# Second-layer outputs written in the place of z, on VectorE one turn ahead and ScalarE behind, with eight z places

**Profile.** How to read it: one execution, slowest core, us unless ns; L and a number is a source line. 1 busy time by engine, 2 the same in 40 slices (tenths; PEclk the granted TensorE clock), 3 DMA queues, 4 the chain that set the end, 5 groups by cost and what they waited for, 6 DMA issues and landing times.

```text
span 1475.5 us, 30788 instructions
## 1 busy us (share of the span) xinstructions
PE 1378.4 (93%) x9164; PEld 826.9 (56%) x9164; DVE 1320.8 (90%) x2204; ACT 1186.1 (80%) x1757; POOL 431.0 (29%) x394
## 2 busy tenths in 40 slices
PE   6999999999999999999999999979999999999920
PEld 3666666666666666666666665654444444444410
DVE  5999899989998999899999999968888888999976
ACT  5898888888888888888888877757777776888866
POOL 4544445434543454345434544210000000000000
PEclk9999999999999999999999999999999999999965
DMA  6989888998899889898889899979999997677789
GB/s 195 207 197 226 216 210 199 227 214 211 199 226 214 213 199 225 211 218 199 221 209 224 199 212 245 227 176 340 332 320 332 332 320 290 228 254 259 255 320 391
DMA packets 654373, 357.55 MB, mean 242 GB/s; under 512 B 603520, under 2 KB 604416, under 8 KB 654080
## 3 DMA queue, kind: packets, MB, share of 16 engines
q1 hardware_dynamic: 654336, 357.10, 88.6%
HBM read 122.69 MB, written 83.89 MB: 140 GB/s over the span
## 4 chain that ended last, share of the span: by engine, by line
PE 85%; DVE 7%; DMA 3%; ACT 3%; issue 2%; POOL 0%; SPq 0%; DVEq 0%; ACTq 0%
PE psum L1202 22%; PE psum L1115 20%; PE psum L1026 14%; PE psum L1027 14%; PE psum L1028 14%; DMA out<-zb 2%; PE psum L1072 2%; DVE p L779 1%; DVE p L775 1%; ACT zb L648 1%; DVE zb L1017 1%; ACT p L572 0%; ACT p L544 0%; DVE tp L770 0%; ACT raw L626 0%
## 5 line engine op out<-in xcount | busy, mean ns | idle before, releaser
L1115 PE MATMUL psum<-tp 128*128 128x512 f16 x1536 | 373.8, 379 | 4.8 <-POOL tp L474 4.7
L779 DVE SCALAR_TENSOR_TENSOR p<-p,rden 128x1024 bf16<-128x1024 f32 x255 | 359.5, 1410 | 3.3 <-ACT p L544 2.7
L775 DVE TENSOR_SCALAR_CACHE_REDUCE p<-psum 128x1024 f32<-128x1024 f32 x256 | 312.1, 1219 | 53.5 <-PE psum L1115 49.7
L544 ACT ACTIVATE p<-p,rden 128x1024 f16<-128x1024 f32 x256 | 294.0, 1148 | 72.9 <-DVE rden L758 71.2
L572 ACT ACTIVATE p<-psum,shift 128x1024 f32<-128x1024 f32 x256 | 284.7, 1112 | 74.6 <-DVE p L775 74.1
L1026 PE MATMUL psum<-pT,g 128*128 128x256 f16 x1024 | 279.1, 273 | 7.0 <-issue 3.8
L1028 PE MATMUL psum<-pT,g 128*128 128x256 f16 x1024 | 279.1, 273 | 0.0
L1027 PE MATMUL psum<-pT,g 128*128 128x256 bf16 x1024 | 279.1, 273 | 0.0
L1115 PEld LDWEIGHTS psum<-tp 128*128 128x128 f16 x1536 | 147.5, 98 | 163.7 <-POOL tp L474 4.9
L490 POOL TENSOR_TENSOR y<-y 128x256 f16<-128x256 f32 x127 | 96.7, 761 | 436.5 <-DVE y L721 436.5
L482 POOL TENSOR_TENSOR x<-x 128x512 bf16<-128x512 f32 x126 | 187.0, 1485 | 24.8 <-ACT x L568 24.6
(11 more groups left out here) (151 smaller groups left out, 2279.3 us busy)
## 6 DMA issues: line engine op xcount, KB each, us to landing
xb<-x SPq DMA_DIRECT2D x32, 1024.0 KB, 8.1
z_scratch<-zb SPq DMA_DIRECT2D x32, 1024.0 KB, 10.1
out<-zb SPq DMA_DIRECT2D x64, 512.0 KB, 3.0
x<-x SPq DMA_DIRECT2D x31, 1024.0 KB, 5.8
xb<-z_scratch SPq DMA_DIRECT2D x44, 512.0 KB, 4.8
y_scratch<-y SPq DMA_DIRECT2D x32, 512.0 KB, 3.0
yb<-y_scratch SPq DMA_DIRECT2D x32, 512.0 KB, 5.3
words<-z_scratch SPq DMA_DIRECT2D x17, 512.0 KB, 5.5
```

Of the source, the lines that this page charges most:

```text
L544: eng.activation(p16[:, nt % RING, 0], p32[:, nt % 2], ACT.Copy, scale=rden[:, nt % 2:nt % 2 + 1]).then_inc(phi_ready, 1)
L775: eng.tensor_scalar(p32[:, t % 2], S[t % 2].rearrange("p a n -> p (a n)"), -SCORE_F, None, ALU.mult, ALU.min, accum_out=shift[:, t % 2:t % ...
L779: eng.scalar_tensor_tensor(p16_lo[:, nt % RING], p32[:, nt % 2], rden[:, nt % 2:nt % 2 + 1], p16[:, nt % RING, 0], op0=ALU.mult, op1=ALU.s ...
L1115: last = eng.matmul(S[t % 2][:, h], tp16[:, par, 0, stat, rows], tp16[:, par, 1, mov, h * HALF:(h + 1) * HALF], start=(stat == 0 and mov = ...
```

**Timings so far.**

- Time, median of 3 (lowest to highest): 1480.19 us (1479.99 to 1481.0)
- Profiled execution, its own time: 1477.26 us
- Its span, first to last instruction: 1475.5 us
- Busy: PE, DVE, ACT, POOL: 1378.4, 1320.8, 1186.1, 431.0 us
- Mean granted TensorE clock: 0.978 of full

**Computes.**

```python
xf = x.reshape(b, c, n)                              # layer 0
g_x = conv1x1(xf, Wg, bg).transpose(0, 2, 1)
theta_x = conv1x1(xf, Wth, bth).transpose(0, 2, 1)
phi_x = conv1x1(xf, Wph, bph)
f_div_C = softmax(einsum('bnc,bcm->bnm', theta_x, phi_x), axis=-1)
y = einsum('bnm,bmc->bnc', f_div_C, g_x).transpose(0, 2, 1)
wy = conv1x1(y, Ww, bw)
z = batchnorm(wy, gamma, beta).reshape(b, c, h, w) + x
a = binary_act(z)                                    # layer 1, values of sign(z)
bw = binarize_weights(weights)                       # alpha * sign(w)
y = conv3x3(a, bw, padding 1)
mu, var = mean and variance of y over batch and space, per channel
out = (y - mu) * rsqrt(var + 1e-5) * gamma1 + beta1 + z
```

**Patch.** Outputs are made where z lies: VectorE computes a1 * s + z into z's place, in the turn before, and ScalarE adds c1 there, after its two copies of convolution planes. The separate output places go, and z has eight places; the first two images of the pass are taken where phase B1 left them. A place is loaded again once its store has landed. In the last pass the resident images are made and stored where they lie, the first one in two pieces of half width. Some steps of the statistics chain are merged, and the shift c1 comes behind the first scaling there.

```diff
+SLOTS = 8
...
-        tout = zb.ap().rearrange("p a k n -> p (a k) n")
+        z_slot = (zb[:, 1, 0], zb[:, 0, 0], zin[:, 0], zin[:, 1], zin[:, 2], zin[:, 3], zb[:, 0, 1], zb[:, 1, 1])
...
-        tail = [b for two in zip(ring_images, resident) for b in two] + resident[RINGED:]
+        pieces = [(resident[0], slice(0, HALF)), (resident[0], slice(HALF, N))]
+        pieces += [(b, slice(0, N)) for b in ring_images[0:4] + [
+            b for two in zip(resident[1:], ring_images[4:]) for b in two] + resident[1 + RINGED - 4:]]
...
-                pairs(eng, 0, B - 1, lambda i, r, n: emit(i, B - 1 - i, r, n), peel_front=4, peel_back=4, unroll=4)
+                pairs(eng, 0, B - 1, lambda i, r, n: emit(i, B - 1 - i, r, n), peel_front=SLOTS, peel_back=SLOTS,
+                      unroll=SLOTS)
             else:
-                for i, b in enumerate(tail):
-                    emit(i, b, i % 4, i // 4)
+                for i, (b, cols) in enumerate(pieces):
+                    emit(i, b, cols, None)
...
+                eng.dma_start(z_slot[r], z_dram[b, half]).then_inc(z_loaded[r], 16)
+
+            def refill(i):
+
+                r = i % SLOTS
+                eng.wait_ge(out_stored[r], 16 * (i // SLOTS + 1))
+                if i + SLOTS < B:
+                    load_z(B - 1 - (i + SLOTS), r, 0)
+                elif i + SLOTS - B < RINGED:
+                    load_z(ring_images[i + SLOTS - B], r, 1)
...
-                    for r in range(4):
+                    for r in range(2, 6):
                         load_z(B - 1 - r, r, 0)
                     eng.wait_ge(wyb_done, 4 * B)
                     eng.wait_ge(words_ready, B)
+                    for r in (6, 7):
+                        load_z(B - 1 - r, r, 0)
...
-                for i, b in enumerate(range(B - 1, -1, -1) if half == 0 else tail):
-                    r = i % 4
-                    eng.wait_ge(out_ready, first + i + 1)
-                    eng.dma_start(out_v[b, half], tout[:, r]).then_inc(out_stored[r], 16)
-                    if half == 0:
-                        load_z(b - 4 if i + 4 < B else ring_images[r], r, int(i + 4 >= B))
+                if half == 0:
+                    for i, b in enumerate(range(B - 1, -1, -1)):
+                        eng.wait_ge(out_ready, i + 1)
+                        eng.dma_start(out_v[b, 0], z_slot[i % SLOTS]).then_inc(out_stored[i % SLOTS], 16)
+                        if i >= 2:
+                            refill(i - 2)
                         if b - 2 in first_unread:
                             load_late_x(first_unread.index(b - 2))
-                    elif b in ring_images:
-                        k = ring_images.index(b)
-                        if k + 4 < RINGED:
-                            load_z(ring_images[k + 4], k % 4, 1)
-            for r in range(4):
-                eng.wait_ge(out_stored[r], 16 * KT * B // 4)
+                    refill(B - 2)
+                    refill(B - 1)
+                else:
+                    for i, (b, cols) in enumerate(pieces):
+                        eng.wait_ge(out_ready, B + i + 1)
+                        if b in ring_images:
+                            k = ring_images.index(b)
+                            eng.dma_start(out_v[b, 1], tail_z(b)).then_inc(out_stored[k % SLOTS], 16)
+                        else:
+                            eng.dma_start(out_v[b, 1, :, cols], tail_z(b)[:, cols]).then_inc(resident_stored, 16)
+                        if i >= 4 and pieces[i - 2][0] in ring_images[0:RINGED - SLOTS]:
+                            refill(B + ring_images.index(pieces[i - 2][0]))
...
-                for i in range(2):
-                    eng.wait_ge(z_stored[i], 16 * (B // 2))
+
+                def shift_out(i, z):
+
+                    wait_alone(eng, scaled_ready, first + i + 1)
+                    eng.activation(z, z, ACT.Identity, bias=c1[:, half:half + 1]).then_inc(out_ready, 1)
 
                 def turn_out(i, b, r, n):
-
-                    wait_alone(eng, out_stored[r], 16 * (first // 4 + n))
-                    eng.activation(tout[:, r], s_all[:, b], ACT.Identity, bias=c1[:, half:half + 1],
-                                   scale=a1[:, half:half + 1]).then_inc(tout_ready, 1)
-                    if half == 0:
-                        copy_first(1, i, plane_banks(4 * (r % 2)))
-                        copy_second(1, i, plane_banks(4 * (r % 2)))
-                        if in_batch(i - 1):
-                            square(1, i - 1, b + 1)
-                        if isinstance(i, int) and i == B - 1:
-                            square(1, i, b)
+                    if half == 1:
+                        shift_out(i, tail_z(b)[:, r])
+                        return
+                    copy_first(1, i, plane_banks(4 * (r % 2)))
+                    copy_second(1, i, plane_banks(4 * (r % 2)))
+                    shift_out(i, z_slot[r])
+                    if in_batch(i - 1):
+                        square(1, i - 1, b + 1)
+                    if isinstance(i, int) and i == B - 1:
+                        square(1, i, b)
 
                 output_turns(eng, half, turn_out)
...
-            def half_rstd(f):
-
-                chain(eng.reciprocal(f(2), f(1)))
-                chain(eng.tensor_tensor(f(3), f(0), f(2), ALU.mult))
-                chain(eng.tensor_tensor(f(4), f(1), f(3), ALU.add))
-                chain(eng.reciprocal(f(3), f(4)))
...
+                    chain(eng.tensor_tensor(shift1, ch1[:, 1], c0[:, :], ALU.add))
...
-                chain(eng.tensor_scalar(aggr[:, one, 0], f(5), 1.0 / (B * N), None, ALU.mult))
-                chain(eng.tensor_tensor(f(6), aggr[:, one, 0], pivot[:, half, 0:1], ALU.add))
+                chain(eng.tensor_scalar(aggr[:, one, 0], f(5), -1.0 / (B * N), None, ALU.mult))
+                chain(eng.tensor_tensor(f(6), aggr[:, one, 0], pivot[:, half, 0:1], ALU.subtract))
                 chain(eng.tensor_tensor(f(7), f(6), f(6), ALU.mult))
                 eng.wait_ge(squares_ready[half], B)
                 chain(eng.tensor_reduce(f(8), squares[:, half].rearrange("p b e -> p (b e)"), AX.X, ALU.add))
                 chain(eng.scalar_tensor_tensor(f(9), f(8), 1.0 / (B * N), f(7), op0=ALU.mult, op1=ALU.subtract))
-                chain(eng.tensor_scalar(aggr[:, one, 1], f(9), 0.0, None, ALU.max))
-                chain(eng.tensor_scalar(f(0), aggr[:, one, 1], alpha2[:, one], EPS, ALU.mult, ALU.add))
+                chain(eng.tensor_scalar(aggr[:, one, 1], f(9), 0.0, alpha2[:, one], ALU.max, ALU.mult))
+                chain(eng.tensor_scalar(f(0), aggr[:, one, 1], EPS, None, ALU.add))
                 root(lambda: None)
-                half_rstd(f)
-                chain(eng.tensor_tensor(a1[:, one], f(3), alpha_g[:, one], ALU.mult))
-                chain(eng.tensor_tensor(f(7), aggr[:, one, 0], a1[:, one], ALU.mult))
-                chain(eng.tensor_tensor(f(8), ch1[:, 1, one], f(7), ALU.subtract))
-                eng.tensor_tensor(c1[:, one], f(8), c0[:, one], ALU.add).then_inc(norm1_ready, 1)
+                chain(eng.tensor_scalar(f(2), f(1), f(1), f(0), ALU.mult, ALU.add))
+                chain(eng.reciprocal(f(3), f(2)))
+                chain(eng.scalar_tensor_tensor(a1[:, one], f(1), alpha_g[:, one], f(3), op0=ALU.mult, op1=ALU.mult))
+
+                def shift_of_outputs():
+
+                    eng.scalar_tensor_tensor(c1[:, one], aggr[:, one, 0], a1[:, one], shift1[:, one],
+                                             op0=ALU.mult, op1=ALU.add).then_inc(norm1_ready, 1)
+
+                def scale_out(b, z, cols):
+
+                    eng.scalar_tensor_tensor(z[:, cols], s_all[:, b, cols], a1[:, one], z[:, cols], op0=ALU.mult,
+                                             op1=ALU.add).then_inc(scaled_ready, 1)
+
+                def scale_first_half(i, b, r, n):
+
+                    if isinstance(i, int) and i < 2:
+                        eng.wait_ge(z_stored[1 - i], 16 * (B // 2))
+                    elif not isinstance(i, int) or slot_loads(r, n):
+                        wait_alone(eng, z_loaded[r], slot_loads(r, n))
+                    scale_out(b, z_slot[r], slice(0, N))
 
                 def turn_out(i, b, r, n):
-                    if half == 0 and in_batch(i + 2):
-                        wait_alone(eng, conv_done[1], PLANES * (i + 1))
-                        inner_planes(b - 2, (r + 1) % 2)
                     if half == 0:
+                        if in_batch(i + 2):
+                            wait_alone(eng, conv_done[1], PLANES * (i + 1))
+                            inner_planes(b - 2, (r + 1) % 2)
                         add_outer(1, i, b, 4 * (r % 2))
-                    if half == 0 and in_batch(i + 2):
-                        outer_planes(b - 2, (r + 1) % 2)
-                    if half == 0:
+                        if in_batch(i + 2):
+                            outer_planes(b - 2, (r + 1) % 2)
```

(70 more changed lines are left out.)

**Predicted.** TensorE was taken to bound the convolution stage, DMA transfers the outputs behind the last matmul. Gains of 0, 5.0, 2.4 and 2.5 us, about 10 us together, gave 1470.2 us, range 1467.0 to 1474.0.

**After the run.** About level: a run takes 0.49% less time than it did.

The changed kernel takes 1470.57 us (median of 5 runs, 1470.12 to 1472.87) beside 1479.99 us before (median of 5 runs, 1475.99 to 1481.0). The ratio on the same chip is 0.9951, with a 95% interval of 0.994 to 0.9961: about 7.2 us of 1480. The medians lie 9.4 us apart, but the runs of one kernel differ by several microseconds: 16 more runs of the kernel before had a median of 1477.86 us, and 1470.57 over that is 0.9951 too. The profiled execution after took 1470.29 us, its span is 1468.5 us.

A forecast was written before the change was run, and what follows sets the result against it.

The forecast's parts named there:

- the sum: Whole kernel: about 10 us less, with the end near 1465.6 instead of 1475.5 us in the trace.
- The rival: Last pass: no engine waits for one of four output places; putting four loads back costs 0 to 1.5 us; no chance given.
- The convolution stage gives 0: Convolution of the second channel half: TensorE's 50.00 of 50 us sets the time, VectorE's 49.28 stays under it; 0 us.
- The assumed price of the scale-and-add: VectorE in the convolution: 1220 ns, taken from the outer planes, for the addition's 1219 ns on 1024 elements.
- Four transfers fewer are 5.0 us: Behind the last matmul: 4 loads and 32 stores remain instead of 8 and 32, at 1.25 us each; 5.0 us less.
- The first store comes 2.4 us sooner: Statistics chain: shorter chain, no last addition ahead and a half-size first piece issue the store near 1418.6, not 1421.0 us.
- the 2.5 us that the old tail lost at its ends: Last pass: places and engines alternated there and the DMA was not full; 2.5 us of the gain.
- 2 us for the last landing: End of the last pass: about 2 us after 36 transfers x 1.25 us = 45 us, until the last has landed.

**Why the time was met, and why the sum behind it was 3 us too large.**

**The main cause: four loads of 512 KB left the last pass.** The outputs behind the last matmul take as long as the DMA engines need, about 1.25 us per transfer of 512 KB (524,288 bytes at 420 GB/s). The change has eight places for z where four were, so eight of the twelve streamed images are loaded ahead of the last pass, in the statistics chain for a part, and 36 transfers remain where 40 did. From the first store to the end it took 54.47 us before and 49.39 us after, 5.1 us less. When four loads were put back into the last pass of the changed kernel, with all else kept, the stretch behind the last matmul grew from 56.4 to 61.8 us. When the kernel before was relieved of four loads and of nothing else (the part of the computation that uses them was left out), it fell from 63.6 to 59.0 us. The rival, that the gain comes from engines no longer waiting for output places, would have left both nearly unchanged. The other 2 us are what the rest of the change gives together: with the four loads put back, the stretch is 1.8 us shorter than in the kernel before, 61.8 us for 63.6.

The prediction went in steps:

- *The convolution stage gives 0, although VectorE has little to spare.* Right. TensorE is busy 50.00 of 50 us before and after, and from the start of the stage to its end it is 168.43 us before and 168.44 us after. The assumed price of the scale-and-add, about 1220 ns, was low: it took 1278 ns, and VectorE went from 49.28 to 49.90 us of 50. Where VectorE does not wait, its turn is now about 5.08 us (its inner planes start at 1381.15, 1386.23 and 1391.30 us) and was 5.02 us (1396.60 to 1401.62), beside 5.18 us of TensorE. So 0.1 us per turn is left; that more would have shown in the time is argued, not tried.
- *Four transfers fewer are 5.0 us.* Right: 5.1 us between the two traces, 5.3 us for putting them back.
- *The first store comes 2.4 us sooner.* Nearly: 2.06 us. Of that 0.40 us came from taking the last addition out of the chain's way (the sum of squares starts 3.46 us behind VectorE's first instruction, where it was 3.86), 0.81 us from fewer steps between it and the first output instruction (1.90 us for 2.71), and 0.85 us from there to the store, through the half-size piece. That last part is not worth having: with the first image in one piece the first store came 0.95 us later and the end 0.3 us earlier, counted from VectorE's first instruction.
- *From the first store on the DMA engines are full, which takes back the 2.5 us that the old tail lost at its ends.* This step failed: the changed kernel loses 4.4 us there, not 2. Time from first store to end, less 1.25 us per transfer, is the loss:

| Kernel | transfers | first store to end, us | loss, us |
|---|---|---|---|
| before | 40 | 54.47 | 4.5 |
| before, four loads fewer | 36 | 49.86 | 4.9 |
| changed | 36 | 49.39 | 4.4 |
| changed, four loads put back | 40 | 54.66 | 4.7 |
| changed, no loads in the last pass | 32 | 43.18 | 3.2 |
| changed, first image in one piece | 36 | 48.10 | 3.1 |

The forecast allowed 2 us for the last landing and nothing else. These windows of the kernel before show where its 4.5 us went, as time in which the DMA engines did not move 420 GB/s (columns: busy us of PE, PEld, DVE, ACT and POOL, granted clock, DMA share, GB/s):

```profile
1420.00:1422.00 2.00, 0.00 (x0) 0.00 (x0) 2.00 (x2) 2.00 (x3) 0.00 (x0) 0.50 0.07 29
1422.00:1424.00 2.00, 0.00 (x0) 0.00 (x0) 2.00 (x3) 1.20 (x3) 0.00 (x0) 0.50 1.01 309
1424.00:1426.00 2.00, 0.00 (x0) 0.00 (x0) 1.20 (x2) 1.18 (x1) 0.00 (x0) 0.50 0.97 313
...
1456.00:1458.00 2.00, 0.00 (x0) 0.00 (x0) 1.98 (x2) 1.99 (x2) 0.00 (x0) 0.50 0.66 268
...
1474.00:1475.50 1.50, 0.00 (x0) 0.00 (x0) 0.00 (x0) 0.00 (x0) 0.00 (x0) 0.50 0.32 131
```

From its first store at 1421.03 to 1426 us 1.9 us are lost. From 1456 to 1474 us, where places and engines alternate without loads, it is 1.2 us, and in the last 1.5 us, while the last store lands, 1.0 us. The changed kernel:

```profile
1418.00:1420.00 2.00, 0.00 (x0) 0.00 (x0) 2.00 (x4) 1.38 (x2) 0.00 (x0) 0.50 0.56 222
1420.00:1422.00 2.00, 0.00 (x0) 0.00 (x0) 2.00 (x3) 1.74 (x2) 0.00 (x0) 0.50 0.68 255
...
1426.00:1428.00 2.00, 0.00 (x0) 0.00 (x0) 2.00 (x3) 1.91 (x3) 0.00 (x0) 0.50 0.98 213
...
1466.00:1468.50 2.50, 0.00 (x0) 0.00 (x0) 0.00 (x0) 0.00 (x0) 0.00 (x0) 0.50 0.49 198
```

So of the 2.5 us that the forecast wanted back, 1.2 us came from the alternation, and these did come back: from 1430 to 1466 us the changed kernel moves 420 GB/s. But its start, up to 1430 us, costs 3.0 us, about 1 us more than the old one. Of these 1.5 us lie behind the two half pieces, up to 1422 us, and 1.0 us at 1426 to 1428 us, with the engines counted as 0.98 busy, just after the first two loads of the pass were issued. The last landing costs 1.3 us. With no loads in the pass the window of 213 GB/s is not there, and the loss is 1.2 us less. Why the DMA engines count as busy in it at half the rate stays open.

So the stretch that the change touches became about 7.1 us shorter, as the ratio of 0.9951 says, not the 10 us of the sum. The time forecast, 1470.2 us, was still met at 1470.57, and that was luck. It was 10 us off a median of 1480.2 us for the kernel before; off the 1477.86 us of the 16 later runs it would have been 1467.9. The last matmul ends at different times from run to run, whatever the kernel: VectorE's first instruction behind it began between 1410.84 and 1415.95 us in traces of six versions. The step at the beginning of the convolution stage, near 1243 us, already came that much earlier or later, and from it to that instruction it is 168.42 to 168.45 us in all six. So the spread comes from ahead of what the change touches. The two medians carry it too, and the ratio taken side by side on one chip is the better measure.

The rate of the last pass is 420 GB/s from 1432 to 1456 us after the change, with loads among the stores at first and stores only later. The Trainium skill (HBM Reference, Specifications (TRN2)) gives about 358 GB/s as a core's share and about 425 GB/s for a core that streams alone. This trace agrees with the second figure.

**What to carry to other kernels.**

Where a last stage is as long as its transfers, count the transfers in it, and ask which of them can run in an earlier stretch where the DMA engines idle: here a chain of tiny operations ran for 7 us with the DMA engines 0.18 busy when four loads were not made early, and each load taken out of the last pass was worth 1.25 us. Busier engines did not raise the rate in the middle of that pass: VectorE was busy 6.19 of 11 us before, at 411 GB/s, and 24.00 of 24 us after, at 420, and the end came 11.3 us behind ScalarE's last pass, when the stores had drained. When a stream's end is forecast from its bytes, add the holes at its start, where the first pieces pass through the engines one after the other, and do not take a rate from the middle as the rate of the whole.

**What was not expected of the hardware.**

- Just after two loads had joined a stream of stores, it moved 213 GB/s for 2 us while the engines were counted as 0.98 busy; a milder case was seen in the kernel before, 309 and 313 GB/s in 1422 to 1426 us at 1.01 and 0.97. Later loads did not slow it so: the kernel before moved 411 GB/s from 1434 to 1445 us with one load per two stores. What makes the difference stays open.
- A scale-and-add with one int16 and one float32 operand took 1278 ns for 1024 elements on VectorE, 5% more than the float32 addition it replaced. ScalarE's shift in place took 1140 ns, where its scale and shift from int16 had taken about 1240. The scale per channel makes the difference rather than the int16 source, as far as the traces show: the squares for the statistics, from int16 with a shift and no scale, took 1138 ns in the kernel before (their result is bf16).
